# Value rounds of a graph-attention kernel issued one at a time, the last two at other places around the head boundary

**Profile.** How to read it: one execution, slowest core, us unless ns; L and a number is a source line. 1 busy time by engine, 2 the same in 40 slices (tenths; PEclk the granted TensorE clock), 3 DMA queues, 4 the chain that set the end, 5 groups by cost and what they waited for, 6 DMA issues and landing times. The chain is left out here.

```text
span 15065.0 us, 289243 instructions
## 1 busy us (share of the span) xinstructions
PE 13629.3 (90%) x87962; PEld 5845.0 (39%) x87962; DVE 12765.1 (85%) x39829; ACT 12307.6 (82%) x14309; POOL 941.5 (6%) x4629
## 2 busy tenths in 40 slices
PE   5779999998999998999999899999989999899987
PEld 3323333333333333333333333333344444444445
DVE  3778888888888888888888788888878988888875
ACT  1468888888888888888888788888878888888871
POOL 0000000000000000000000000000000000000000
PEclk8989999999999999999999999999999999999997
DMA  6352333332222222222222222222233333333345
GB/s 241 107 141 60 63 61 60 63 61 81 57 56 58 56 56 82 56 58 56 56 58 56 81 57 56 58 56 56 58 80 75 75 74 79 80 75 73 75 99 172
DMA packets 1347747, 1137.92 MB, mean 76 GB/s; under 512 B 875197, under 2 KB 1180245, under 8 KB 1336806
## 3 DMA queue, kind: packets, MB, share of 16 engines
q1 hardware_dynamic: 1347638, 1136.60, 29.7%
HBM read 1011.68 MB, written 135.90 MB: 76 GB/s over the span
## 5 line engine op out<-in xcount | busy, mean ns | idle before, releaser
L1244 DVE CUSTOM_DVE_ANT_0 arena<-psP,arena 128x452 f32<-128x452 f32 (+3 forms) x16896 | 9977.5, 621 | 1455.1 <-PE psP L766 1332.2
L993 ACT ACTIVATE arena<-psS 128x1024 f32<-128x1024 f32 (+1 forms) x8448 | 7538.9, 916 | 878.6 <-PE psS L771 596.7
L771 PE MATMUL psS<-arena 75*128 75x512 bf16 (+1 forms) x16896 | 5291.9, 357 | 893.0 <-ACT psS L971 523.2
L766 PE MATMUL psP<-arena 72*128 72x452 bf16 (+1 forms) x16893 | 5403.5, 362 | 90.2 <-DVE part_max L1244 55.7
L971 ACT ACTIVATE psS<-arena 128x1024 f32<-128x1024 f32 (+1 forms) x4608 | 4271.3, 927 | 295.3 <-DMA arena<-adj_t 149.1
L803 PE MATMUL psO<-arena 128*32 128x512 f32 (+4 forms) x36864 | 4030.6, 525 | 0.8 <-ACT arena L993 0.8
L766 PEld LDWEIGHTS psP<-arena 72*128 72x128 bf16 (+1 forms) x16893 | 1703.0, 106 | 3939.4 <-DVE part_max L1244 2728.3
L1261 DVE TENSOR_TENSOR psS<-psS,arena 128x512 f32<-128x512 f32 (+1 forms) x3840 | 2424.5, 631 | 255.2 <-PE psS L771 254.8
L771 PEld LDWEIGHTS psS<-arena 75*128 75x128 bf16 x16896 | 1556.5, 99 | 2321.1 <-ACT psS L971 976.7
L793 PE MATMUL psS<-ident,arena 128*128 128x128 f32 (+1 forms) x14080 | 2122.6, 269 | 0.0
L793 PEld LDWEIGHTS psS<-ident,arena 128*128 128x128 f32 (+1 forms) x14080 | 1777.4, 141 | 441.5 <-issue 7.7
(11 more groups left out here) (113 smaller groups left out, 2786.4 us busy)
## 6 DMA issues: line engine op xcount, KB each, us to landing
arena<-k_parts SPq DMA_DIRECT2D x1536, 380.8 KB
arena<-in_adj SPq DMA_DIRECT2D x30, 2708.0 KB, 12.4
arena<-q_parts SPq DMA_DIRECT2D x3072, 24.0 KB
arena<-v_tiles SPq DMA_DIRECT2D x768, 88.0 KB, 3.0
arena<-in_adj SPq DMA_DIRECT2D x39, 1354.0 KB, 8.8
arena<-att_out SPq DMA_DIRECT2D x84, 576.0 KB, 7.4
att_out<-arena SPq DMA_DIRECT2D x2048, 18.0 KB
arena<-q_parts SPq DMA_DIRECT2D x1536, 15.5 KB
```

What stands on the lines that cost most here:

```text
L766: pe.matmul(psP[0:r, c % 3, 0:w], q_max[s.j][0:KQ, t * P:t * P + r], k_max[s.j][0:KQ, cc * CW:cc * CW + w], start=True, stop=True).then_in ...
L771: return pe.matmul(psS[:, pair(s.j, u) + x, 0:kind.w].rearrange("p (t n) -> p t n", t=kind.nt), k_exp[s.j][0:KQ + 3, c * P:(c + 1) * P], q ...
L993: act.activation(probs[:, u, :, 0:w], psS[:, slot:slot + 2, 0:w], ACT.Exp, scale=2.0)\
L1244: dve.tensor_tensor_reduce(junk[0:r, c % 3, 0:w], psP[0:r, c % 3, 0:w], adj_rows[0:r, t, cc * CW:cc * CW + w], 1.0, LOWEST, ALU.add, ALU.m ...
```

**Timings so far.**

| what | before |
|---|---|
| median of 3 runs | 15069.62 us |
| the profiled execution: own time, span | 15066.75 us, 15065.0 us |
| TensorE matmul (PE) busy | 13629.3 us, 90% |
| VectorE (DVE) busy | 12765.1 us, 85% |
| ScalarE (ACT) busy | 12307.6 us, 82% |
| GpSimd (POOL) busy | 941.5 us, 6% |
| DMA | 1137.92 MB, mean 76 GB/s |

**Reference program.**

```python
def _L2_gnn_ref(x, spatial_encoding, edge_encoding, Wq, Wk, Wv, Wo):
    n, d = x.shape                      # 2708, 128
    h = Wq.shape[0] // d                # 8
    scale = d ** (-0.5)
    q = (x @ Wq.T).reshape(d, n, h)     # d is the head index: 128 heads of size 8
    k = (x @ Wk.T).reshape(d, n, h)
    v = (x @ Wv.T).reshape(d, n, h)
    a = jnp.einsum('dnh,dmh->dnm', q, k) * scale
    a = a + spatial_encoding + edge_encoding      # both are adj
    a = jax.nn.softmax(a, axis=2)
    out = jnp.einsum('dnm,dmh->dnh', a, v)
    out = out.reshape(n, h * d)
    return out @ Wo.T
```

**Patch.** In the full-width blocks rounds 0 to 3 stay in units 3, 5, 7 and 9; round 4 goes from the next head's unit 0 to unit 10 of its own head, behind that unit's first score and a wait for the exponential of unit 9; round 5 goes from the next head's unit 1 to its unit 0, behind two scores and a wait for the old head's last exponential. The narrow blocks, where rounds 0 and 1 stood together in unit 5, 2 and 3 in unit 9, and 4 and 5 in the next head's unit 1, take the same places. ScalarE's copy of the sums goes from unit 2 to unit 0 in the narrow blocks.

```diff
--- before.py
+++ after.py
@@ -322,17 +322,13 @@
 
             return [(s, c) for c in range(s.kind.chunks)] if s else []
 
-        def old_rounds(s, u):
-
-            if s.kind is MAIN:
-                return range(ROUNDS - 2 + u, ROUNDS - 1 + u) if u < 2 else ()
-            return range(ROUNDS - 2, ROUNDS) if u == 1 else ()
+        def old_rounds(before, u):
+
+            return (ROUNDS - 1,) if u == 0 else ()
 
         def rounds_at(s, u):
 
-            if s.kind is MAIN:
-                return range((u - 3) // 2, (u - 1) // 2) if u >= 3 and u % 2 else ()
-            return range((u - 5) // 2, (u - 1) // 2) if u in (5, 9) else ()
+            return {3: (0,), 5: (1,), 7: (2,), 9: (3,), 10: (4,)}.get(u, ())
 
         def spread(n, u):
 
@@ -830,16 +826,21 @@
                     for u in range(UNITS):
                         unit(s, u, turn)
                         here = jobs[spread(len(jobs), u):spread(len(jobs), u + 1)]
-                        for n, c in here[0:1]:
+                        early = 2 if u == 0 else 1
+                        for n, c in here[0:early]:
                             score(n, c, freed)
                         if before:
-                            for rnd in old_rounds(s, u):
+                            for rnd in old_rounds(before, u):
+                                if u == 0:
+                                    pe.wait_ge(exp_done[before.j], UNITS)
                                 values(before, rnd)
                         if rounds_at(s, u) and 0 in rounds_at(s, u):
                             pe.wait_ge(v_padded, turn + 1)
                         for rnd in rounds_at(s, u):
+                            if u == UNITS - 1:
+                                pe.wait_ge(exp_done[s.j], UNITS - 1)
                             values(s, rnd)
-                        for n, c in here[1:]:
+                        for n, c in here[early:]:
                             score(n, c, freed)
                     before = s
                 if freed[0]:
@@ -851,7 +852,6 @@
 
             def last_values(s):
                 pe.wait_ge(exp_done[s.j], UNITS)
-                values(s, ROUNDS - 2)
                 values(s, ROUNDS - 1)
 
             pipeline(pe, first_scores, two_heads, last_values)
@@ -995,7 +995,7 @@
                         if u in (0, 2, 4, 6, 8):
                             act.wait_ge(exp_done[s.j], u + 1)
                             seed(s, u + 2)
-                        if u == (0 if s.kind is MAIN else 2) and before:
+                        if u == 0 and before:
                             act.wait_ge(pv_rounds, ROUNDS * turn + ROUNDS)
                             keep_sums(before)
                         if u == UNITS - 2 and n1 and not (turn == 1 and after):
```

**Effect.** New time over old: 0.9729, so faster.

The kernel after takes 14827.82 us in the median of four runs (14633.03 to 15410.64), the one before 15073.5 us in the median of four (15068.06 to 15079.09). Against the kernel before the ratio is 0.9729, 95% interval 0.9692 to 0.9767, which is 14665 us: about 408 us less. Two of the four runs had a mean granted TensorE clock of 0.943 and 0.910 and are not in the ratio, which rests on 14633.03 and 14698.15 us. The profiled execution took 14633.03 us, with a span of 14631.2 us at a granted clock of 0.967, against 0.973 before.

What follows compares the result with a forecast made beforehand. In the full-width blocks the kernel was taken to be bound by TensorE's order of work, not its capacity. The sum was 15070 - 512 (full-width) - 90 (narrow), about 14470 us, range 14310 to 14720.

Steps and rivals of the forecast that it cites:

- full-width term: Full-width blocks, between heads: filling two TensorE holes gains 1.0 of 1.24 us a head, 512 us in all.
- narrow term: Narrow blocks: single rounds in place of pairs gain 0.3 to 0.4 us a head net, 90 us over 256 heads.
- smoother feeding: Narrow blocks: VectorE, starved 1.35 us a head, gets back 0.8 us, before 0.48 us for three more bursts.
- way to a slower kernel: First units: TensorE waits for the old head's last exponential, holes return, narrow bursts cost 0.48 us: about 15190 us; slower 0.05.

**Why the prediction was right, and one term of it too large.**

The forecast was 14470 us, 600 less than before, in a range of 14310 to 14720; by the ratio the kernel takes 14665 us, 408 less. Direction and mechanism were right, and the size was two thirds of what was forecast.

**The main cause.** The gain is idle time of TensorE and ScalarE where one full-width head ends and the next begins. There TensorE stood 0.62 us for the seed of the next head's first unit (the adjacency that ScalarE writes ahead of the logits) and another 0.62 us for an exponential, which came late because ScalarE waited 1.2 us for the sums, the last value round of which stood too far back in TensorE's list. With both rounds moved in the full-width blocks alone the kernel took 14684.35 us, 394 us less than before, nearly the whole measured gain. The two moves have shares of their own: the fifth round moved alone brought 0.50 us a head (14818.4 us), the sixth alone 0.32 us (14908.23 us), both 0.77 us.

**The full-width term, 1.0 us a head, was mis-sized; it measured 0.77.** The forecast took 1.0 of the 1.24 us of idle time and gave VectorE's small margin as the reason for the rest. Of the 1.24 us, 0.46 came back as a new wait of TensorE, for VectorE to free the banks of the scores. Every second head did gain 1.07 us. The others gained 0.43 us: there VectorE's loop over pairs of heads turns and begins the next head's maxima 0.7 us later than in the short heads, and the score banks come free late. Before, VectorE's loop turned as slowly (0.82 us from the reduction to the first maximum), but every head took 19.43 to 19.44 us, so that the turn cost nothing, and none of the rows that the forecast rests on showed it. With both moves everywhere and VectorE's loop turned half as often (14637.93 us), every second long head fell from 18.99 to 18.54 us. If the turn cost nothing in any head, the mean would fall by an estimated 0.45 / 2 = 0.22 us, about what is missing between 0.77 and 1.0. Over 512 heads the term was 512 us and is 394.

**The narrow term, 90 us, was right at the full clock and came to little in all.** A narrow head fell by 0.43 us at the full clock, some 110 us over 256 heads, against 0.3 to 0.4 us forecast; VectorE's wait for scores fell by 0.76 us a head, where smoother feeding was estimated to return 0.8. But with and without the single rounds in the narrow blocks the kernel's ratios are 0.9729 (0.9692 to 0.9767) and 0.9739 (0.9722 to 0.9755): no difference that can be told. The forecast did not reckon with TensorE's clock. In the profiled execution TensorE's clock was granted at one half for 106, 58 and 106 us at the two changes into narrow blocks, where a narrow head takes 23.4 us and not 13.3; in four traces with the old order there these stretches lasted 34 us at most. In that execution they took back some 73 us of the 110, and the narrow blocks, with their changes of block, gave 47 us net. How much is lost differs between executions: with single rounds and VectorE's loop turned half as often, four executions ran from 14565.23 us at a mean granted clock of 0.968 to 14659.09 us at 0.960, while the four with both moves and the old narrow order lie within some 7 us, at 0.972 to 0.973. The clock's part is read from traces and clocks; no run took it away by itself.

**The way to a slower kernel did not come.** It was that TensorE, which runs its list in order, would stand at its new wait for the old head's last exponential. Over the whole span the value rounds' idle time on TensorE before an exponential is 0.2 us.

**What to carry to other kernels.**

Where an in-order engine stands idle at the seam between two work items, look in its list for work whose inputs are ready by then, and move it there; look as well for what another engine waits for that stands too far back in the same list. Price the gain from the idle time at the seam, but then ask which engine is next, and what it does at the seam that its old waits hid: loop turns and bookkeeping show only once those waits are gone. Where a change touches two kinds of stages, time each alone; a gain in one can carry the result while the other brings nothing that can be told.

**What the runs showed of the hardware that had not been expected.**

A turn of VectorE's loop over pairs of heads cost 0.45 us where nothing hid it (18.99 against 18.54 us a head), and the profile showed it as a wait for a matmul that had already ended. The Trainium skill, Advanced Engine Details and Errata, section Control Flow Timing, gives about 108 ns for a compare-and-branch; the measured turn, with the counter and register instructions that go with it, is four times that, and no run times the branch alone.

At a change into the narrow blocks TensorE was busy for 70.41 of 100 us. Behind it, with single rounds, it stayed at the lower of its two clock levels, 1.2 GHz (granted clock 0.50), for 106 us, and then ran at 2.4 GHz (1.00) for the rest of the first narrow block. The Trainium skill, TensorE: Matmul & The Clock Gate, section What's actually happening, has activity release the throttle. This trace does not bear that out as it stands: 91.38 busy us in a stretch of 100 us did not release it. With the value rounds in pairs the lower level lasted 34 us at most at these changes (four traces); with single rounds and VectorE's loop turned half as often it lasted 106 and 99 us. What keeps it there was not tried.
